# Two buffers for pair sums, one count for each attention chunk, and an attention gate whose steps stand at other tiles

## The chip, the cores and the metric

The kernel runs on one core of a Trainium2 chip. Its time is the device time of one execution in microseconds. Before the change it is 3131.88 us (median of 3 runs, 3129.5 to 3142.95).

## The reference, cut to what matters

Four graph layers stand one behind the other on 4096 nodes with 128 features, each followed by `x = layernorm(x + layer(x))`. The first three (message passing with small networks, a gated unit, and a normalised two-sided convolution) multiply the whole adjacency matrix several times. The change touches the fourth, a graph attention with 4 heads of 32 channels:

```python
attn = jnp.einsum('nhc,mhc->hnm', q, k) / np.float32(np.sqrt(C))
mask = adj == 0.0
neg = jnp.where(mask[None], -jnp.inf, attn)
m = jnp.max(neg, axis=-1, keepdims=True)
e = jnp.where(mask[None], 0.0, jnp.exp(neg - m))      # where a row is not empty
denom = jnp.sum(e, axis=-1, keepdims=True)
out = jnp.einsum('hnm,mhc->hnc', e / denom, v)
x_r = x @ Ws + bs
beta = jax.nn.sigmoid(jnp.concatenate([out, x_r, out - x_r], axis=-1) @ Wb)
return beta * x_r + (1.0 - beta) * out
```

## The kernel before

The kernel has two parts. Part one holds the first three layers and is not touched, but for the place of some bias rows in SBUF. Part two is the attention. Queries are cut into 8 chunks of 512, keys into 32 tiles of 128, so there are 256 tiles of work, written out in the order (chunk c, tile t).

In one tile TensorE computes four score blocks of 128 keys x 512 queries (`score`, L1106: a matmul adds the mask, L1113, a second adds the scores, L1115). ScalarE takes the exponential of each into one of four slots of `E` (L1011). A tile later TensorE multiplies the four blocks by the values (`sum_values`, L1124). Between these, TensorE works through "side" items of four PSUM banks: for the next chunk it needs the row maxima, so it also computes plain scores in the other orientation (128 "score" items a chunk, L1082, 4 in an even tile and 5 in an odd one, in tiles 0 to 29), and VectorE reduces each with the mask (L1253). `side_order` (L775) is the list of them; it also holds the queries of the chunk after next, the transposed maxima ("maximum", L1050) and three items of the chunk just finished: "xr", "turn" and "rest". All engines follow this one list.

VectorE makes the masks. At the head of each even tile it turns two raw tiles into `mask_t` (L1225) and one raw block into `mask_q` (L1232); SyncE loads both raw buffers over its own queue, and issues the next load when the mask before it has been made.

The denominators are summed by GpSimd. For each pair q of tiles (16 a chunk) it adds two slots of `E` in two halves of 128x1024 (L935) into `E_pair`, and for pairs 1 to 14 it starts a DMA that adds `E_pair` onto `E_sum` (L940, `accum_op=ALU.add`). Pair 0 is written straight into `E_sum`, and pair 15 stays in `E_pair`. There is one `E_pair`, so the add of pair q waits for the DMA of pair q-1 of the same half (`sum_in`). ScalarE may write a slot of `E` again only when its pair has been added (L1008): the exponentials of tile 2q+4 wait for pair q. GpSimd's add also waits for VectorE's two masks of tile 2q+2 (L933, L934).

In the next chunk, `count(c, 0)` at the end of tile 1 multiplies the 16 blocks of `E_sum` by a column of ones (L1146), `count(c, 1)` at the end of tile 3 does it with `E_pair`, and `gate_parts` (L1155, L1159) follows it. GpSimd's pair 0 waits for the first count and pair 1 for the second. VectorE then takes the finished chunk through its gate: `divide` in tile 6 (L1318 to L1327), the "turn" item and `mix` in tile 8 (L1332, L1335), "rest" and the statistics in tile 10, `finish_norm` in tile 14 (L142). `divide` and `finish_norm` stand behind the masks of their tiles, and `mix` inside the items of tile 8. In the last chunk VectorE sums the exponentials itself (`add_last`, L1353).

Of the kernel before, what the change touches and what calls it, by code (L numbers as in the profile page):

```python
# [19 lines left out]
ALU = mybir.AluOpType  # L20
ACT = mybir.ActivationFunctionType
AX = mybir.AxisListType

P = 128
# [30 lines left out]
(RUV3, RVU3, RBV, RBS, RWX, RWD) = range(6)  # L55
# [22 lines left out]
def graph_kernel(nc, x, adj, adj_t, weights, bias_cols, bias_rows, wq_rep, wk, bq_rep, bk_col,  # L78
                 wv, ws_perm, wb_cols, out):
    ctx = ExitStack()  # L80
    with ctx:
# [14 lines left out]
        rows = sb("rows", [P, 6, D])  # L96
# [53 lines left out]
        with part:  # L150

            agg = sb("agg", [P, 2, PAIR], where=part)
            U = sb("U", [P, NT, D], where=part)
# [119 lines left out]
            with nc.Block() as block:  # L273
# [77 lines left out]
                def _(act):  # L351
                    def load_constant(i):

                        dst, src = ((w_sb[:, :, :], weights), (cols[:, :], bias_cols),
                                    *((rows[:, r, :], bias_rows[r].partition_broadcast(P)) for r in range(6)),
# [181 lines left out]
                def _(dve):  # L537
                    chain = Chain(dve, dve_chain)

                    def constants():  # L540
# [19 lines left out]
                        chain.link(nc.vector.tensor_tensor(rows[:, RWX, :], rows[:, RWX, :], rows[:, RWD, :],  # L560
                                                           ALU.subtract))
                        for g, of in enumerate((ws_sb[:, :], rows[:, RBS, :])):
                            chain.link(nc.vector.tensor_tensor(rows[:, RWD, :], of, rows[:, RWX, :], ALU.mult))
                            chain.link(nc.vector.tensor_reduce(gate_x[:, g:g + 1], rows[:, RWD, :], AX.X, ALU.add))
# [39 lines left out]
                    def tail(h, before, last, k, step):  # L604
# [8 lines left out]
                        if last < GRU and step == 8:  # L613
# [4 lines left out]
                                rows[:, r3:r3 + 1, :].broadcast_to([P, PT, D]), ALU.add).then_inc(pre_ready, 1)  # L618
# [71 lines left out]
        E_pair = sb("E_pair", [P, HEADS * CHUNK])  # L690
# [58 lines left out]
        MOVED = PAIRS - 2  # L749
# [8 lines left out]
        XR_AT, GATE_AT, TURN_AT, REST_AT, NORM_AT, STORE_AT = 6, 7, 8, 10, 14, 18  # L758
        QUERY_AT = (15, 17, 19, 21)
# [11 lines left out]
        den_cols = (slice(0, 16), slice(16, 32))  # L771
        part_cols = slice(32, 48)
        gate_x_cols = slice(48, 52)

        def side_order(c):  # L775
# [15 lines left out]
            if c + 1 < NC:  # L791
                t = 0
                for tile in range(QT):
# [5 lines left out]
                    order[t + 2].insert(0, ("maximum", c + 1, tile))  # L799
# [40 lines left out]
        with nc.Block() as block:  # L840
# [67 lines left out]
            def _(pool):  # L908
# [8 lines left out]

                for c in range(NC - 1):
                    for q in range(PAIRS):
                        if c > 0 and 2 * q == REST_AT + 2:  # L920
                            rsqrt(pool, LAST_NORMS + 2 + c - 1, QT)
                        for hp in range(2):
                            part_ = slice(2 * hp * CHUNK, 2 * (hp + 1) * CHUNK)

                            pool.wait_ge(exp_done, HEADS * (NT * c + 2 * q + 1) + 2 * hp + 2)
                            if q == 0 and c > 0:
                                pool.wait_ge(counted, 2 * (c - 1) + 1)
                            elif q == 1 and c > 0:
                                pool.wait_ge(counted, 2 * c)
                            elif q > 1:  # L930
                                pool.wait_ge(sum_in[hp], 16 * (MOVED * c + q - 1))

                            pool.wait_ge(mask_t_ready, PAIRS * c + q + 3)  # L933
                            pool.wait_ge(mask_q_ready, min(QUARTERS * (c + 1) + q + 4, QUARTERS * NC))  # L934
                            pool.tensor_tensor((E_pair if q else E_sum)[:, part_], E[:, q % 2, part_],  # L935
                                               E[:, 2 + q % 2, part_], ALU.add).then_inc(pair_added, 1)
                            if 1 <= q <= MOVED:

                                pool.wait_ge(pair_added, 2 * (PAIRS * c + q) + hp + 1)
                                pool.dma_start(E_sum[:, part_], E_pair[:, part_], accum_op=ALU.add)\  # L940
                                    .then_inc(sum_in[hp], 16)
# [85 lines left out]
            def _(pe):  # L1027
# [101 lines left out]
                def count(c, part):  # L1129


                    if part == 0:
# [327 lines left out]
```

## Time and profile before

| | |
|---|---|
| median of 3 runs | 3131.88 us |
| profiled execution | 3144.0 us, its span 3142.2 us |
| part two, chunks 0 to 7 | 1828.2 to 3142.2 us of the span |
| busy: PE, DVE, ACT, POOL | 93%, 80%, 55%, 51% of the span |
| mean granted TensorE clock | 0.947 |

PE is TensorE, PEld its weight loads, DVE VectorE, ACT ScalarE, POOL GpSimd, SP SyncE. Busy shares are means over the whole span. The granted clock is a share of 2.4 GHz; the profile shows it at 1.0 or at 0.5. A chunk is taken to begin where its first exponential starts, and a tile likewise.

### The profile page before, as it was taken

Reading aid. Unit: us, or ns where it says so; the run is one execution under the profiler, and the core shown is the slowest. Engines: PE = TensorE matmul, PEld = TensorE weight load, DVE = VectorE, ACT = ScalarE, POOL = GpSimd, SP = SyncE. Lnnn points to the kernel's source line nnn. Section 1 sums busy time; section 2 is a strip of 40 time slices with the busy share of each in tenths; the row PEclk is TensorE's granted clock in tenths of the full one; section 3 lists DMA queues with packets and bytes.
Section 4 is the critical chain, followed back from the end, with each engine's and each line's share of the span. In section 5 each row is a group of like instructions: output and inputs, shape, how many; then the busy total and the mean of one; then the engine's idle time right before and its main releaser. Section 6 shows DMA issues by size and latency. Waiting matters only on the chain. (4 is left out here: it accounts for less than half of the span.)

```text
span 3142.2 us, 38484 instructions
## 1 busy us (share of the span) xinstructions
PE 2915.7 (93%) x12987; PEld 1894.2 (60%) x13088; DVE 2507.8 (80%) x3698; ACT 1721.5 (55%) x1869; POOL 1596.3 (51%) x971
## 2 busy tenths in 40 slices
PE   8999999999999998989987888999898989998998
PEld 6778877787777766678875443434343443434443
DVE  6988887888888977788888988586868787677857
ACT  5666666666665566667653144454544445353544
POOL 3555554554554434256544036565665656575720
PEclk9999999999999999999997789898999999899989
DMA  9999998999988787689985468686877879596931
GB/s 376 346 344 349 347 330 318 346 337 333 345 319 318 283 296 256 241 294 358 353 296 174 124 181 202 161 206 171 205 183 186 202 174 218 146 221 154 215 83 48
DMA packets 169837, 788.57 MB, mean 251 GB/s; under 512 B 17841, under 2 KB 23729, under 8 KB 104113
## 3 DMA queue, kind: packets, MB, share of 16 engines
q1 hardware_dynamic: 139296, 681.63, 60.8%
q0 software_dynamic: 28224, 102.77, 17.6%
q8 instruction: 103, 1.69, 0.2%
q10 hardware_dynamic: 2128, 1.78, 0.2%
q14 instruction: 86, 0.70, 0.1%
HBM read 674.96 MB, written 2.10 MB: 215 GB/s over the span
## 5 line engine op out<-in xcount | busy, mean ns | idle before, releaser
L572 DVE TENSOR_TENSOR adj_lo<-raw,adj_hi 128x2048 fp32r<-128x2048 f32 x512 | 1197.1, 2357 | 238.0 <-ACT adj_hi L373 235.9
L373 ACT ACTIVATE adj_hi<-raw 128x2048 fp32r<-128x2048 f32 x512 | 978.7, 1916 | 482.2 <-DMA raw<-adj_t_dram 317.2
L1011 ACT ACTIVATE E<-psum 128x512 f32<-128x512 f32 x1024 | 578.6, 596 | 656.8 <-PE psum L1115 562.2
L1253 DVE CUSTOM_DVE_ANT_0 masked<-psum,mask_q 128x512 bf16<-128x512 f32 x896 | 572.2, 686 | 211.7 <-PE psum L1082 208.2
L935 POOL TENSOR_TENSOR E_pair<-E 128x1024 f32<-128x1024 f32 x210 | 522.8, 2489 | 356.6 <-DMA E_sum<-E_pair 113.4
L453 PE MATMUL psum<-adj_hi,x_hi 128*128 128x512 f32 x2048 | 586.3, 409 | 35.0 <-POOL x_lo L337 19.0
L1115 PE MATMUL psum<-Q,K 98*128 98x512 f32 x1024 | 596.1, 616 | 10.6 <-ACT E L1011 9.5
L460 PE MATMUL psum<-adj_lo,x_hi 128*128 128x512 f32 x2048 | 557.1, 394 | 14.7 <-DVE adj_lo L572 14.5
L456 PE MATMUL psum<-adj_hi,x_lo 128*128 128x512 f32 x2048 | 558.2, 395 | 4.2 <-issue 4.2
L453 PEld LDWEIGHTS psum<-adj_hi,x_hi 128*128 128x128 f32 x2048 | 386.7, 191 | 144.9 <-issue 39.7
L460 PEld LDWEIGHTS psum<-adj_lo,x_hi 128*128 128x128 f32 x2048 | 386.1, 190 | 107.8 <-DVE adj_lo L572 27.4
L456 PEld LDWEIGHTS psum<-adj_hi,x_lo 128*128 128x128 f32 x2048 | 391.4, 191 | 88.6 <-issue 4.6
L1113 PE MATMUL psum<-mask_t,ident_b 128*128 128x512 bf16 x923 | 378.3, 410 | 33.4 <-ACT E L1011 33.2
L1082 PE MATMUL psum<-K,Q 96*128 96x512 f32 x896 | 366.1, 455 | 41.6 <-DVE maxima L1253 35.3
L335 POOL CAST x_hi<-U 128x256 fp32r<-128x256 f32 x128 | 192.5, 1504 | 331.9 <-PE psum L460 330.3
L1082 PEld LDWEIGHTS psum<-K,Q 96*128 96x128 f32 x896 | 170.0, 200 | 263.2 <-DVE maxima L1253 183.3
L1113 PEld LDWEIGHTS psum<-mask_t,ident_b 128*128 128x128 bf16 x1024 | 105.1, 103 | 352.0 <-issue 184.9
L1124 PE MATMUL psum<-E,values 128*32 128x512 f32 x2048 | 283.7, 627 | 0.0
L335 POOL CAST x_hi<-V 128x256 fp32r<-128x256 f32 x96 | 133.7, 1392 | 273.5 <-PE psum L460 273.5
L337 POOL TENSOR_TENSOR x_lo<-U,x_hi 128x256 fp32r<-128x256 f32 x128 | 215.6, 1684 | 18.8 <-POOL x_hi L335 0.4
L1115 PEld LDWEIGHTS psum<-Q,K 98*128 98x128 f32 x1024 | 218.2, 213 | 0.1
L940 POOL DMA_DIRECT2D E_sum<-E_pair x196 | 180.5, 921 | 70.8 <-POOL E_pair L935 70.8
(154 smaller groups left out, 2234.4 us busy)
## 6 DMA issues: line engine op xcount, KB each, us to landing
raw<-adj_t_dram SPq DMA_DIRECT2D x448, 1024.0 KB, 7.0
E_sum<-E_pair POOLq DMA_DIRECT2D x196, 512.0 KB, 5.6
raw<-adj_dram SPq DMA_DIRECT2D x64, 1024.0 KB, 5.8
raw_q<-adj_dram SPq DMA_DIRECT2D x128, 512.0 KB, 5.6
raw_t<-adj_t_dram SPq DMA_DIRECT2D x128, 512.0 KB, 4.7
K<-E SPq DMA_DIRECT2D x96, 64.0 KB, 2.0
out_dram<-y SPq DMA_DIRECT2D x8, 256.0 KB, 5.9
w_sb<-weights_dram ACTq DMA_DIRECT2D x1, 960.0 KB, 8.8
```

The lines of the kernel that those rows point to most:

```text
L335: pool.tensor_copy(x_hi[:, slots, :], source[:, n:n + 2, :]).then_inc(stage_hi, 1)
L373: act.activation(adj_hi[:, slot, :], raw[:, slot, :], ACT.Copy, **sums)\
L453: nc.tensor.matmul(accumulator(hs, b), x_hi[:, slot, :], adj_hi[:, slot, b * BANK:(b + 1) * BANK], start=first, stop=False)
L456: nc.tensor.matmul(accumulator(hs, b), x_lo[:, slot, :], adj_hi[:, slot, b * BANK:(b + 1) * BANK], start=False, stop=False)
L460: mm = nc.tensor.matmul(accumulator(hs, b), x_hi[:, slot, :], adj_lo[:, slot, b * BANK:(b + 1) * BANK], start=False, stop=final)
L572: nc.vector.tensor_tensor(adj_lo[:, slot, :], raw[:, slot, :], adj_hi[:, slot, :].bitcast(F32), ALU.subtract)\
L935: pool.tensor_tensor((E_pair if q else E_sum)[:, part_], E[:, q % 2, part_], E[:, 2 + q % 2, part_], ALU.add).then_inc(pair_added, 1)
L1011: act.activation(E[:, exp_slot(t), h * CHUNK:(h + 1) * CHUNK], bank(h % 2), ACT.Exp)\
L1082: mm = nc.tensor.matmul(dst, Q[0:96, c % 3, h, t * P:(t + 1) * P], K[0:96, h, kc * CHUNK:(kc + 1) * CHUNK], start=True, stop=True)
L1113: nc.tensor.matmul(bank(h % 2), ident_b[:, :], mask_t[:, (t // 2) % 2, t % 2, :], start=True, stop=False)
L1115: nc.tensor.matmul(bank(h % 2), K[0:98, h, t * P:(t + 1) * P], Q[0:98, c % 3, h, :], start=False, stop=True).then_inc(scores_done, 1)
L1253: nc.vector.tensor_tensor_reduce(out=masked[:, number % 2, :], in0=src, in1=mask_q[:, at:at + CHUNK], scale=1.0, scalar=FLOOR, op0=ALU.add ...
```

## The change

`E_pair` becomes two buffers, used in turn. All 16 pairs go to `E_sum` by DMA: pair 0 is copied, pairs 1 to 15 are added onto it. Pairs 0 and 1 are added into the two buffers without waiting for a count; their four DMAs are issued behind both, once the count of the chunk before has read `E_sum`. There is one count a chunk, in tile 4, and `gate_parts` follows it. On VectorE `divide` (tile 6), `mix` (tile 10, no longer inside "turn") and `finish_norm` (tile 16) stand ahead of the masks of their tiles; "xr", "turn" and "rest" are in tiles 5, 7 and 11; the queries move from tiles 15 to 21 to tiles 19 to 25; the first three "maximum" items of a chunk come two tiles later. Four bias rows that only part one uses move to memory that part two reuses, which makes room for the second buffer. The last chunk sums into `E_pair[0]`.

```diff
-        E_pair = sb("E_pair", [P, HEADS * CHUNK])
+        E_pair = sb("E_pair", [P, 2, HEADS * CHUNK])
-        XR_AT, GATE_AT, TURN_AT, REST_AT, NORM_AT, STORE_AT = 6, 7, 8, 10, 14, 18
-        QUERY_AT = (15, 17, 19, 21)
+        COUNT_AT, XR_AT, DIVIDE_AT, GATE_AT, TURN_AT, MIX_AT, REST_AT, NORM_AT, STORE_AT = 4, 5, 6, 7, 7, 10, 11, 16, 18
+        QUERY_AT = (19, 21, 23, 25)
...
-                    order[t + 2].insert(0, ("maximum", c + 1, tile))
+                    order[t + 4 if tile < QT - 1 else t + 2].insert(0, ("maximum", c + 1, tile))
...
+                def add_pair(c, q, hp):
+                    part_ = slice(2 * hp * CHUNK, 2 * (hp + 1) * CHUNK)
+                    pool.wait_ge(exp_done, HEADS * (NT * c + 2 * q + 1) + 2 * hp + 2)
+                    at_least(pool, sum_in[hp], 16 * (PAIRS * c + q - 1))
+                    pool.wait_ge(mask_t_ready, PAIRS * c + q + 3)
+                    pool.wait_ge(mask_q_ready, min(QUARTERS * (c + 1) + q + 4, QUARTERS * NC))
+                    pool.tensor_tensor(E_pair[:, q % 2, part_], E[:, q % 2, part_], E[:, 2 + q % 2, part_], ALU.add)\
+                        .then_inc(pair_added, 1)
+                def move_pair(c, q, hp):
+                    part_ = slice(2 * hp * CHUNK, 2 * (hp + 1) * CHUNK)
+                    pool.wait_ge(pair_added, 2 * (PAIRS * c + q) + hp + 1)
+                    if q == 0:
+                        at_least(pool, counted, c)
+                        pool.dma_start(E_sum[:, part_], E_pair[:, 0, part_]).then_inc(sum_in[hp], 16)
+                    else:
+                        pool.wait_ge(sum_in[hp], 16 * (PAIRS * c + q))
+                        pool.dma_start(E_sum[:, part_], E_pair[:, q % 2, part_], accum_op=ALU.add)\
+                            .then_inc(sum_in[hp], 16)
...
                         for hp in range(2):
+                            add_pair(c, q, hp)
+                            if q > 1:
+                                move_pair(c, q, hp)
+                        if q == 1:
+                            for early in range(2):
+                                for hp in range(2):
+                                    move_pair(c, early, hp)
...
-                        if c > 0 and t in (1, 3):
-                            count(c - 1, t // 2)
-                        if c > 0 and t == 3:
+                        if c > 0 and t == COUNT_AT:
+                            count(c - 1)
                             gate_parts(c - 1)
...
+                        if c > 0 and t == DIVIDE_AT:
+                            divide(c - 1)
+                        if c > 0 and t == MIX_AT:
+                            mix(c - 1)
+                        if c > 0 and t == NORM_AT:
+                            finish_norm(c - 1)
                         if t % 2 == 0 and t + 2 < NT:
                             make_mask_t(c, t // 2 + 1)
...
-                        if c > 0 and t == XR_AT:
-                            divide(c - 1)
-                        if c > 0 and t == NORM_AT:
-                            finish_norm(c - 1)
```

## Rows read from the trace of the kernel before

**Rows 1.** The chain that ended last, on the page: shares of the span.
```profile
PE 18%; DMA 9%; issue 7%; DVE 6%; POOL 6%; ACT 1%; POOLq 0%; DVEq 0%; ACTq 0%
```

**Rows 2.** Windows, chunks 0, 5: stretch, length, busy us by engine, clock, DMA share, GB/s.
```profile
1828.20:1981.90 153.70, 141.20 (x646) 60.41 (x657) 119.86 (x304) 77.11 (x136) 94.27 (x56) 0.95 0.82 203
...
2661.00:2828.80 167.80, 155.27 (x749) 73.94 (x761) 126.83 (x333) 78.82 (x140) 103.40 (x61) 0.94 0.76 186
```

**Rows 3.** Windows, chunk 5: tiles 1-2; 3-4; 5-8; 9; 15; 16-25; 26-31.
```profile
2665.00:2682.10 17.10, 15.10 (x74) 9.44 (x74) 7.67 (x23) 4.66 (x8) 9.59 (x4) 0.80 0.47 139
2682.10:2698.70 16.60, 16.60 (x90) 10.97 (x90) 7.14 (x21) 4.67 (x8) 6.51 (x4) 0.79 0.46 115
2698.70:2717.60 18.90, 17.92 (x92) 8.30 (x94) 17.18 (x45) 9.55 (x19) 8.33 (x5) 1.00 0.59 139
2717.60:2728.40 10.80, 6.48 (x27) 2.71 (x26) 9.32 (x18) 2.88 (x6) 4.69 (x4) 0.84 0.69 166
...
2749.70:2756.90 7.20, 5.07 (x24) 1.89 (x23) 7.04 (x21) 2.97 (x5) 5.25 (x4) 1.00 1.02 269
2756.90:2800.80 43.90, 43.90 (x214) 19.24 (x218) 36.20 (x103) 26.04 (x46) 29.74 (x18) 1.00 0.94 228
2800.80:2828.80 28.00, 25.33 (x117) 10.43 (x119) 19.49 (x49) 13.95 (x26) 20.46 (x12) 0.94 0.85 199
```

**Rows 4.** The chain in order of time, chunk 3: start, us, link; undisturbed tiles.
```profile
2443.86 1.00 PE psum L1124 x8
...
2448.09 1.00 PE psum L1124 x8
...
2452.08 1.00 PE psum L1124 x8
```

**Rows 5.** Windows, chunk 7, tiles 1 and 2.
```profile
2999.30:3014.90 15.60, 14.45 (x65) 8.45 (x64) 5.49 (x5) 4.54 (x9) 4.37 (x2) 0.67 0.32 79
```

**Rows 6.** Timeline of PE at both counts of chunk 3: start, us, instruction, idle before it.
```profile
2330.73 6.25 PE L1146 MATMUL psum<-ones,E_sum 128*128 128x1 f32 x32 [2.38 <-DMA E_sum<-E_pair]
...
2347.28 3.63 PE L1146 MATMUL psum<-ones,E_pair 128*128 128x1 f32 x32
...
2351.66 1.55 PE L1159 MATMUL psum<-gate_x,V 128*128 128x1 f32 x8
```

**Rows 7.** Lines L1321 and L1332: count, then ns min/median/max, first and last start.
```profile
L1321 DVE SCALAR_TENSOR_TENSOR denoms<-denoms x8: 174/2254/2257, 2028.6 to 3131.2; 128x16 f32<-128x16 f32 x8
...
L1332 DVE TENSOR_TENSOR xr<-xr,att x8: 691/2466/2470, 2039.7 to 3132.9; 128x512 f32<-128x512 f32 x8
```

**Rows 8.** Timeline of DVE: two gate steps in chunk 3, and at the kernel's end.
```profile
2380.41 3.91 DVE L1335 SCALAR_TENSOR_TENSOR att<-xr,beta,att 128x128 f32<-128x128 f32 x4
...
2410.57 3.28 DVE L142 TENSOR_SCALAR y<-y,norm_mv,norm_rstd 128x128 f32<-128x128 f32 x4 [0.90 <-POOL norm_rstd L135]
...
3133.65 1.14 DVE L1335 SCALAR_TENSOR_TENSOR att<-xr,beta,att 128x128 f32<-128x128 f32 x4
...
3138.50 1.11 DVE L142 TENSOR_SCALAR y<-y,norm_mv,norm_rstd 128x128 f32<-128x128 f32 x4 [1.12 <-POOL norm_rstd L135]
```

**Rows 9.** Timeline of POOL, chunk 3: one pair, its first add and second DMA.
```profile
2430.34 2.37 POOL L935 TENSOR_TENSOR E_pair<-E 128x1024 f32<-128x1024 f32 x1 [1.38 <-ACT E L1011]
...
2436.70 0.87 POOL L940 DMA_DIRECT2D E_sum<-E_pair  x1 [0.38 <-POOL E_pair L935]
```

**Rows 10.** Waits, the whole span: who waited for whom, us in total, times, longest.
```profile
POOL E_pair L935 <- DMA E_sum<-E_pair: 113.4, 57, 5.1
...
ACT E L1011 <- POOL E_pair L935: 77.6, 30, 5.6
```

**Rows 11.** Landing times of L940's DMAs; windows of chunk 3 and chunk 0.
```profile
DMA to landing us min/median/max: 4.5/5.6/10.1
...
2431.00:2439.20 8.20, 8.20 (x40) 3.60 (x38) 6.33 (x18) 4.69 (x9) 5.90 (x5) 1.00 1.01 245
...
1890.70:1928.30 37.60, 33.12 (x149) 13.81 (x150) 30.83 (x71) 18.25 (x33) 25.26 (x15) 0.95 0.80 186
```

More of the change, by code:

```diff
@@ L53 @@
 (BUV1, BUV2, BVU1, BVU2, BMSG, BIR, BIZ, BIN, BHR, BHZ, BHN) = range(11)
-(RUV3, RVU3, RBV, RBS, RWX, RWD) = range(6)
+(RBV, RBS) = range(2)
+(RUV3, RVU3, RWX, RWD) = range(4)
 CONSTANTS = 15
@@ L95, in graph_kernel @@
         minus_half = sb("minus_half", [P, PT])
-        rows = sb("rows", [P, 6, D])
+        rows = sb("rows", [P, 2, D])
         wq_sb = sb("wq_sb", [P, HEADS, 3 * C])
@@ L152, in graph_kernel @@
             agg = sb("agg", [P, 2, PAIR], where=part)
+            rows_1 = sb("rows_1", [P, 4, D], where=part)
             U = sb("U", [P, NT, D], where=part)
@@ L354, in load_constant @@
                         dst, src = ((w_sb[:, :, :], weights), (cols[:, :], bias_cols),
-                                    *((rows[:, r, :], bias_rows[r].partition_broadcast(P)) for r in range(6)),
+                                    *((rows[:, r, :], bias_rows[r].partition_broadcast(P)) for r in range(2)),
+                                    *((rows_1[:, r, :], bias_rows[2 + r].partition_broadcast(P)) for r in range(4)),
                                     (wq_sb[:, :, :], wq_rep), (wk_sb[:, :], wk), (bq_sb[:, :], bq_rep),
@@ L617, in tail @@
                                 per_tile(pre[:, :]), per_tile(scratch(before, k)),
-                                rows[:, r3:r3 + 1, :].broadcast_to([P, PT, D]), ALU.add).then_inc(pre_ready, 1)
+                                rows_1[:, r3:r3 + 1, :].broadcast_to([P, PT, D]), ALU.add).then_inc(pre_ready, 1)
                             dve.wait_ge(pre_ready, pair + 1)
@@ L748, in graph_kernel @@
         PAIRS = NT // 2
-        MOVED = PAIRS - 2
         QUARTERS = QT * 4
@@ L918, in _ @@
                 for c in range(NC - 1):
                     for q in range(PAIRS):
-                        if c > 0 and 2 * q == REST_AT + 2:
+                        if c > 0 and 2 * q == REST_AT + 1:
                             rsqrt(pool, LAST_NORMS + 2 + c - 1, QT)
                         for hp in range(2):
[L923 to L941, printed above, removed]
@@ L1191, in _ @@
                 side(("xr", NC - 1))
-                count(NC - 1, 0)
+                count(NC - 1)
                 gate_parts(NC - 1)
@@ L1404, in _ @@
                 divide(NC - 1)
-                sides([("turn", NC - 1), ("rest", NC - 1)])
+                sides([("turn", NC - 1)])
+                mix(NC - 1)
+                sides([("rest", NC - 1)])
                 finish_norm(NC - 1)
```

52 lines of the change are left out of this document (23 added, 29 removed).

## The prediction, made before the changed kernel was built or run

> **What bounds the kernel now.** I read the chain of waits first. Its shares add up to less than half of the span, because part one hands over between engines too often to be followed, but it holds two strange members: DMA with 9% and GpSimd with 6%, though neither computes anything that is large [rows 1]. So I cut part two into chunks and a chunk into tiles. Chunk 5 stands for chunks 1 to 6, which last 167.6, 170.8, 172.8, 167.9, 167.8 and 167.1 us; chunk 0 lasts 153.7 [rows 2].
>
> TensorE is the bound. In chunk 5 it is busy for 155.3 of 167.8 us at a mean clock of 0.94 [rows 2], and in tiles 16 to 25 it is busy for all 43.9 us at full clock [rows 3]. Undisturbed tiles follow each other by 4.23 (odd) and 3.99 us (even) [rows 4], 8.22 a pair of tiles. Tiles 30 and 31 have no side scores; the 22 tiles of chunk 7 without them take 3.36 us each. So 30 tiles of 4.11 and two of 3.36 make 130 us, and the rest of the 167.8 is what the change can reach.
>
> Where it sits is seen in the tiles of chunk 5 [rows 3], beside 8.2 a pair: tiles 1-2 17.1 us, 3-4 16.6, 5-8 18.9 (for 16.4), tile 9 10.8 (for 4.2), tile 15 7.2 (for 4.2), 26-31 28.0 (for 23.2). There are three kinds. Counts: 32 records of a one-column matmul, 3.63 us at full clock, 6.25 when the clock has fallen behind a wait of 2.38 [rows 6]. The clock is at its lower level (1.2 of 2.4 GHz) for part of the stretch behind either count, hence the means of 0.80 and 0.79 [rows 3]. Gate steps: one subtraction takes 2.47 us at the median and 0.69 at best, one 16-column instruction 2.25 and 0.17 [rows 7], four others 3.91 against 1.14 and 3.28 against 1.11 [rows 8]; the best cases are those in which GpSimd adds nothing. TensorE waits for VectorE's side banks meanwhile: 6.5 of 10.8 us busy in tile 9. And GpSimd's lateness: its adds wait 113 us for the DMAs out of the single buffer, and the exponentials wait 78 us for the adds [rows 10].
>
> **The change, part by part,** for a chunk of 1 to 6.
>
> (a) The count at tile 1 goes. Tiles 1-2 take 17.1 us here, 17.8, 14.7, 19.0, 14.8 and 14.1 in the others, mean 16.3; without the count 8.2. That is -8.0. The one that stays moves to tile 4. It waits for the last DMA of E_sum, and that is issued about 7 us into the chunk and lands by 13 (5.6 us, at most 10.1 [rows 11]), while tile 4 ends at 20.5: 7 us of slack. Its price is that of tiles 3-4 now: 16.6 - 8.2 = 8.4, of which 3.6 are the count, 2.4 gate_parts (from the end of the count to the end of [rows 6]'s last row) and the rest the lower clock. It is 0 by difference; if the count itself ran at the lower clock, +2.6 (6.25 - 3.63). Bounds for (a): -8.6 and -5.4.
>
> (b) `divide` ahead of the masks. GpSimd's pair 2 waits for those masks, so nothing of it can run yet; 2.25 becomes 0.17, less 2.1 us on VectorE. Of tiles 5-8's 2.5 us over, "xr" and "turn" keep 1.2. So -1.3, between 0 and -2.
>
> (c) `mix` in tile 10 ahead of the masks. In steady tiles GpSimd is done with a pair 7.2 us after it begins [rows 9] and begins the next only with the next masks, 8.2 later: about 1 us free, and the step itself holds the masks back. 6.4 us become 0.69 + 1.14 = 1.8. Tile 9 has 10.8 - 4.2 = 6.6 over; TensorE runs up to four side banks ahead, so the 1.8 costs it 0.5 at most. -6.0, between -6.6 and, if only half of it leaves GpSimd's adds, -3.
>
> (d) `finish_norm` likewise: 3.28 becomes 1.11, and the wait of 0.9 for the square root goes, as it stands two tiles later. Tile 15 has 3.0 over here (3.1 to 4.3 in the others): -2.8, between -1.3 and -3.1.
>
> (e) Two buffers. GpSimd's cycle is now add, start, landing, about 2.7 + 5.6 = 8.3 us a pair, and 10.7 when a landing takes 8, against TensorE's 8.2. With two buffers it is the larger of 7.2 [rows 9] and one landing. So the lateness goes: tiles 26-31 are 4.9 over in the mean of six chunks, tile 0 1.5. -6.4. At worst, 0.
>
> (f) What is late next: the DMAs. In two tiles 2 loads and 2 moves of 512 KB must pass, 2.10 MB. In the undisturbed window they get 245 GB/s at a share of 1.01 [rows 11]: 8.56 us, more than 8.22. Tiles 3 to 27 are then paced by them, +0.34 on 12.5 pairs: +4.3. The bounds are 0 and +15 (222 GB/s, the lowest undisturbed window: 9.46 a pair). Four moves more a chunk (32 for 28) fall into tiles 5 to 7, where the share is 0.59 [rows 3]: nothing.
>
> (g) The new queue on GpSimd. The moves of pairs 0 and 1 wait for the count, until about 24 us; two landings, one behind the other, free GpSimd at 32. Its next add waits for exponentials and masks of tiles 5 and 6, at about 34, because TensorE stood still for the count. 0; if landings take 8, +3. The masks stand behind the moved steps by 1 to 2 us; SP's loads and pair 2's, 4's and 7's adds wait with them, but the exponentials need the pairs only two tiles later. 0.
>
> Extra transposes, queries and "maximum" items only change places: 0. The same for the bias rows.
>
> Sum: -8.0 - 1.3 - 6.0 - 2.8 - 6.4 + 4.3 = -20.2, six chunks -121. Chunk 7 has no side scores and an idle GpSimd: only (a), 15.6 us [rows 5] against 6.7, -9. Chunk 0 has no counts: 153.7 us [rows 2] against 130 + 4 of queries and maxima + 4.3 (f), and here (g) costs: the two early pairs' landings come in a row without a pause of TensorE, about +4. So 142, -11. In all -141 on the profiled 3144.0: 3003. The median of the runs is 0.9961 of the profiled execution, so 2992.
>
> As a check from the other side: chunk 5's 155.3 us busy at 0.94 are 146 at full clock, less 3.6 for one count, plus 3.4 of lower clock behind the other and (f)'s 4.3, give 150; 167.8 - 20.2 is 148.
>
> A rule on (b) to (d): the Trainium skill, page "SBUF — State Buffer", section "Who interferes with whom", says that a VectorE instruction with two SBUF inputs and a GpSimd instruction that reads SBUF take a shared pair of ports in turn, each for its whole length. [Rows 7] agree: 0.17 us becomes 2.25, an add's length. By it, whoever begins first wins, so a step saves only if GpSimd is really done; that is the third rival.
>
> **The rivals.**
>
> Second, the DMAs bind harder. In chunk 0 they move only 186 GB/s at a share of 0.80 [rows 11]. At 222 GB/s all of tiles 8 to 31 take 12 x 9.46: +11 a chunk against (f) (12 x 0.9), so -9 for six chunks, -9 for chunk 7, 0 for chunk 0: -63, 3081, scaled 3069; half of that excess gives 3031. For: a share of 1.01. Against: six chunks hold 8.2 for tiles 16-23.
>
> The Trainium skill, page "DMA: Bandwidth & Descriptors", section "Issuing engines are not separate DMA queues", says that transfers of all issuing engines share 16 DMA engines and interleave. By it the moves and loads cannot pass side by side for free, which favours this rival.
>
> Third, GpSimd, now allowed to be late, still adds when VectorE comes to its moved steps. Then (b) to (d) shrink from 10.1 to about 2: +8 x 6 = +48, 3040. For: nothing in the code keeps pair 4's second half from running over tile 10. Against: in [rows 9] it is done in time.
>
> Fourth, slower. Chunk 0, the one chunk without counts, falls to 37.6 us for 7 tiles and more [rows 11]: 186 GB/s, 11.3 a pair. The stop at tile 1 may be what puts the transfers back in step in the others. If all chunks run so from tile 8 on: 12 x 11.3 = 136, with the first eight tiles at 43 that is 179, +10 x 6, chunk 0 +17, chunk 7 -9: +68, 3200 scaled. It makes things slower from 10.5 us a pair (200 GB/s) on. Against: in chunk 0 the share is 0.80, so it is GpSimd's single buffer that waits, and that goes.
>
> Fifth, the change does what it says and something gives it all back, 3130.
>
> **How the numbers follow.** Chances: forecast 0.60, harder DMAs 0.17, late GpSimd 0.11, slower 0.06, nothing 0.06. Faster by over 0.5% (what can be told from no change) 0.88, within 0.5% 0.06, slower 0.06. The terms' favourable bounds, with (f) at 0, sum to -26.7 a chunk: six of them, -9, and -15 for chunk 0 give 2960, scaled 2948; the unfavourable ones, with (f) at its own value, to -5.4: 3106 and 3094. Neither end comes unless every term goes one way, so the range leaves a little off below and reaches above to the second rival and past the third: 2955 to 3070.
>
> **What would show it.** In the changed profile: tiles 1-2 of chunk 5 at 8.2 us and full clock; one 32-record count at the end of tile 4 with no wait ahead of it; L1332 at 0.69 and L1321 at 0.17 in all eight chunks; GpSimd's wait for its DMAs below 30 us and ScalarE's for GpSimd below 10; pairs of steady tiles at 8.5, with a DMA share near 1. A chunk near 149 us. Wrong would be: steady pairs at 9 or more, long gate steps, or the exponentials of tile 8 waiting for pair 2.

## The result, and the profile after

The changed kernel takes 3006.26 us (median of 4 runs, 3004.29 to 3011.52), the kernel before, on the same chip, 3134.78 us (3129.5 to 3142.95). The ratio is 0.959, 95% interval 0.9565 to 0.9616: 4.1% faster. Forecast were 2992 us and a range of 2955 to 3070. The profiled execution took 3006.88 us with a span of 3005.1, so 137.1 us less than the 3144.0 of before; the working had -141.

A total so near says little of its steps. The stretches of a chunk are the same in both kernels if they are cut where the exponentials of a tile start; the table has their mean lengths over chunks 1 to 6, from the starts of ScalarE's exponentials in the two traces, beside what the prediction had for them.

| us a chunk | before | after | measured | predicted |
|---|---|---|---|---|
| tiles 0 to 5 (counts, gate_parts, xr) | 42.9 | 37.4 | -5.5 | -9.5 |
| tiles 6 to 8 (divide) | 14.6 | 13.1 | -1.5 | -1.3 |
| tiles 9, 10 (mix) | 15.2 | 8.2 | -7.0 | -6.0 |
| tiles 11 to 14 | 17.2 | 19.8 | +2.6 | 0 |
| tile 15 (finish_norm) | 7.5 | 4.2 | -3.3 | -2.8 |
| tiles 16 to 31 | 71.6 | 67.8 | -3.8 | -4.9 |
| DMAs pace steady tiles (3 to 27) | | | 0 (see "No moves") | +4.3 |
| chunk | 169.0 | 150.5 | -18.5 | -20.2 |

Six chunks give -111; chunk 0 gives -14.6, chunk 7 -7.2, and part one, which is not changed, -4.4. Together 137.

The windows of chunk 5 by stretch, in the changed kernel (stretch, length, busy us of PE, PEld, DVE, ACT, POOL, granted clock, DMA share, GB/s), are tiles 0-3; 4-5; 9-10; 11-14; 15; 16-25; 26-31:

```profile
2568.80:2587.20 18.40, 16.90 (x84) 7.21 (x82) 15.25 (x38) 9.29 (x18) 14.68 (x9) 1.00 1.04 258
2587.20:2604.60 17.40, 17.40 (x98) 11.90 (x97) 6.99 (x20) 4.72 (x9) 8.00 (x7) 0.80 0.62 176
...
2617.70:2625.90 8.20, 8.20 (x43) 3.60 (x41) 7.77 (x24) 4.55 (x9) 5.59 (x4) 1.00 0.95 238
2625.90:2648.10 22.20, 20.63 (x91) 8.90 (x89) 18.86 (x55) 9.71 (x18) 16.14 (x10) 0.85 0.91 218
2648.10:2652.30 4.20, 4.20 (x23) 1.85 (x21) 3.37 (x14) 2.27 (x4) 3.71 (x3) 1.00 0.91 255
2652.30:2696.30 44.00, 44.00 (x215) 18.94 (x214) 37.48 (x106) 26.11 (x45) 33.43 (x20) 1.00 0.99 237
2696.30:2719.90 23.60, 23.37 (x124) 10.09 (x123) 17.68 (x51) 14.63 (x26) 17.41 (x11) 1.00 1.02 237
```

They answer to [rows 3]. In tiles 9, 10 and 15, where TensorE stood still before, its busy time is the length, and the clock is 1.00. Tiles 26 to 31 fell from 28.0 to 23.6. Two stretches still hold idle TensorE: tiles 0-3 (16.9 of 18.4) and 11-14 (20.6 of 22.2, at a clock of 0.85). Chunk 5 is the longest of the six in tiles 11-14; the others take 19.3 us. Tiles 1-2 of this chunk take 9.6 us, where 8.2 was forecast.

The gate's instructions in the changed kernel (count, ns min/median/max, first and last start), which answer to [rows 7, 8]:

```profile
L1325 DVE SCALAR_TENSOR_TENSOR denoms<-denoms x8: 174/175/177, 2002.0 to 2994.1; 128x16 f32<-128x16 f32 x8
...
L1337 DVE TENSOR_TENSOR xr<-xr,att x8: 689/898/926, 2019.1 to 2995.8; 128x512 f32<-128x512 f32 x8
...
L1340 DVE SCALAR_TENSOR_TENSOR att<-xr,beta,att x32: 342/346/354, 2020.0 to 2997.3; 128x128 f32<-128x128 f32 x32
```

L1325 is short in all eight chunks now, where the median was 2.25 us, and so are all 32 instructions of L1340. The subtraction takes 0.90 us at the median, against 2.47: short, though not the 0.69 forecast.

The waits over the whole span (who waited for whom, us, times, longest) and the landing times of GpSimd's moves:

```profile
POOL E_sum L938 <- DMA E_sum<-E_pair: 122.0, 67, 3.8
...
ACT E L1022 <- POOL E_pair L927: 56.9, 30, 4.5
...
DMA to landing us min/median/max: 4.5/7.3/9.7
```

Against [rows 10, 11] the wait for the DMAs has not gone. It has moved from the add to the start of the next move (L938), and ScalarE's wait for GpSimd is 56.9 us, for 77.6. Forecast were below 30 and below 10. A landing takes 7.3 us at the median where it took 5.6.

The shares of the chain that ended last, on the page, which answer to [rows 1]:

```profile
PE 14%; DMA 13%; issue 8%; DVE 5%; POOL 3%; ACT 1%; POOLq 0%; DVEq 0%; ACTq 0%
```

DMA has risen from 9% to 13%. The experiment without moves shows that this wait is harmless in steady tiles.

### The profile page after: what moved, and what is told of

Read it like the earlier page. It is cut to its first block and busy times, and to the rows that moved or that the text cites. A ratio compares the mean times of both kernels' runs of the same rounds, so it can differ in the third digit from the quotient of the medians.

```text
span 3005.1 us, 38374 instructions
## 1 busy us (share of the span) xinstructions
PE 2846.2 (95%) x12864; PEld 1857.3 (62%) x12864; DVE 2487.9 (83%) x3691; ACT 1719.4 (57%) x1869; POOL 1602.7 (53%) x999
## 5 line engine op out<-in xcount | busy, mean ns | idle before, releaser
L927 POOL TENSOR_TENSOR E_pair<-E 128x1024 f32<-128x1024 f32 x224 | 576.6, 2585 | 221.7 <-ACT E L1022 130.7
L1126 PE MATMUL psum<-Q,K 98*128 98x512 f32 x1024 | 577.2, 597 | 0.0
L464 PE MATMUL psum<-adj_lo,x_hi 128*128 128x512 f32 x2048 | 556.8, 394 | 17.2 <-DVE adj_lo L576 17.2
L1124 PE MATMUL psum<-mask_t,ident_b 128*128 128x512 bf16 x1024 | 408.8, 399 | 24.9 <-ACT E L1022 23.9
L1093 PE MATMUL psum<-K,Q 96*128 96x512 f32 x896 | 352.2, 442 | 14.4 <-DVE maxima L1261 13.5
L338 POOL CAST x_hi<-U 128x256 fp32r<-128x256 f32 x128 | 172.4, 1347 | 343.6 <-PE psum L464 342.2
L1093 PEld LDWEIGHTS psum<-K,Q 96*128 96x128 f32 x896 | 163.8, 193 | 224.7 <-DVE maxima L1261 152.4
L938 POOL DMA_DIRECT2D E_sum<-E_pair x210 | 189.2, 901 | 190.2 <-DMA E_sum<-E_pair 122.0
L1135 PE MATMUL psum<-E,values 128*32 128x512 f32 x2048 | 274.4, 608 | 0.0
L340 POOL TENSOR_TENSOR x_lo<-U,x_hi 128x256 fp32r<-128x256 f32 x128 | 225.3, 1760 | 18.8 <-POOL x_hi L338 0.4
L1126 PEld LDWEIGHTS psum<-Q,K 98*128 98x128 f32 x1024 | 211.4, 206 | 0.5 <-issue 0.3
```

Source lines behind the costliest of these rows:

```text
L464: mm = nc.tensor.matmul(accumulator(hs, b), x_hi[:, slot, :], adj_lo[:, slot, b * BANK:(b + 1) * BANK], start=False, stop=final)
L927: pool.tensor_tensor(E_pair[:, q % 2, part_], E[:, q % 2, part_], E[:, 2 + q % 2, part_], ALU.add)\
L1093: mm = nc.tensor.matmul(dst, Q[0:96, c % 3, h, t * P:(t + 1) * P], K[0:96, h, kc * CHUNK:(kc + 1) * CHUNK], start=True, stop=True)
L1124: nc.tensor.matmul(bank(h % 2), ident_b[:, :], mask_t[:, (t // 2) % 2, t % 2, :], start=True, stop=False)
L1126: nc.tensor.matmul(bank(h % 2), K[0:98, h, t * P:(t + 1) * P], Q[0:98, c % 3, h, :], start=False, stop=True).then_inc(scores_done, 1)
L1135: mm = nc.tensor.matmul(bank(OUT_BANK)[h * C:(h + 1) * C, :], values[:, t, h * C:(h + 1) * C], E[:, exp_slot(t), h * CHUNK:(h + 1) * CHUNK ...
```

## The experiments

Ratios are to the kernel before on the same chip in the same rounds, with their 95% intervals. Between experiments only ratios and stretches are compared, as the chips differ (3134.78 to 3144.14 us for the kernel before). All stretch lengths below are means over chunks 1 to 6, worked out as in the table above.

**One buffer's wait with two buffers.** From pair 2 on the add of pair q waits for the move of pair q-1, as it had to with one buffer; the rest is the changed kernel. (A move is a DMA of half a pair onto `E_sum`.)

```diff
-                    at_least(pool, sum_in[hp], 16 * (PAIRS * c + q - 1))
+                    at_least(pool, sum_in[hp], 16 * (PAIRS * c + (q if q > 1 else 0)))
```

> The changed kernel, but from pair 2 on the add of pair q waits for the DMA of pair q-1 of its half, as with one buffer. Theory A (the second buffer's share is its own: chunk 0's 14.5 us, tiles 26-31's 4.5 us a chunk and little else): 3006 + 42 = 3048. Rival B (a late GpSimd also meets the moved gate steps, so they grow long again): 3065 or more, with L1337 near 2.4 us. Rival C (the second buffer gives nothing, because the DMAs at a share near 1 set the pace): 3010.

3085.34 us, ratio 0.984 (0.9785 to 0.9896). A chunk takes 162.2 us, 11.7 more than in the changed kernel. The mix step stays short (0.92 us), so the loss is not in the gate: tiles 16 to 25 take 50.3 us (44.2 in the changed kernel) and tiles 26 to 31 28.0 (23.6). Its waits:

```profile
ACT E L1022 <- POOL E_pair L927: 186.9, 73, 5.7
...
POOL E_pair L927 <- DMA E_sum<-E_pair: 164.9, 75, 4.9
```

The size is that of B and the mechanism is neither. The second buffer is worth 79 us (3085.34 less 3006.26): 70 in chunks 1 to 6, where its term had 38 (6 x 6.4), and 14.4 in chunk 0, where the prediction had 11; chunk 7 gives 2 back. With short gate steps a single buffer makes steady tiles late, which it hardly did in the kernel before (43.5 us for tiles 16 to 25).

**The gate's steps back in their old places.** Changed kernel, with the step numbers 6, 8, 10, 14, `mix` in the "turn" item, and `divide` and `finish_norm` behind the masks.

```diff
-        COUNT_AT, XR_AT, DIVIDE_AT, GATE_AT, TURN_AT, MIX_AT, REST_AT, NORM_AT, STORE_AT = 4, 5, 6, 7, 7, 10, 11, 16, 18
+        COUNT_AT, XR_AT, DIVIDE_AT, GATE_AT, TURN_AT, MIX_AT, REST_AT, NORM_AT, STORE_AT = 4, 6, 6, 7, 8, 8, 10, 14, 18
...
+                        mix(item[1])
```

> The changed kernel with the gate's steps where they were: xr and divide in tile 6 and finish_norm in tile 14 behind the masks, mix within turn in tile 8, rest in tile 10. Theory A (the moved steps save tiles 6 to 15's 9.2 us in each of six chunks): 3006 + 55 = 3061, long steps back at 2.25 and 2.47 us. Rival B (with the second buffer GpSimd's adds would no longer meet them, or VectorE has room for them): 3030 or less.

3063.6 us, ratio 0.9774 (0.9723 to 0.9824): theory A to 3 us, but not by its sum. A had tiles 6 to 15 at 9.2 us a chunk; they are 13.3 longer than in the changed kernel, and other tiles give 3.9 of it back.

Tiles 9 and 10 take 16.8 us (8.2 in the changed kernel, 15.2 before); the subtraction takes 2.47. Tile 15 takes 11.9 us, more than the 7.5 of the kernel before: with two buffers `finish_norm` meets more of GpSimd's adds. VectorE in chunk 3, where the same four instructions took 3.28 us [rows 8]:

```profile
2367.82 6.07 DVE L144 TENSOR_SCALAR y<-y,norm_mv,norm_rstd 128x128 f32<-128x128 f32 x4 [0.92 <-POOL norm_rstd L137]
```

`divide` is a miss of theory A. Though it stands behind the masks again, its instruction is short in all eight chunks, and tiles 6 to 8 take 13.1 us as in the changed kernel (14.6 before):

```profile
L1326 DVE SCALAR_TENSOR_TENSOR denoms<-denoms x8: 174/176/176, 2006.9 to 3050.9; 128x16 f32<-128x16 f32 x8
```

Tiles 16 to 31 are about as good as in the changed kernel (67.0, 67.8). Tiles 0 to 5 take 34.3 us here, 8.6 less than before, where (a) and (e) had 9.5 together. In the changed kernel they take 37.4: with the gate's steps moved, 3.1 us of this come back, of which some 0.6 are the "xr" item in tile 5.

**The gate's steps alone.** The kernel before with the new places of the gate's steps, the maxima and the queries only.

```diff
-        XR_AT, GATE_AT, TURN_AT, REST_AT, NORM_AT, STORE_AT = 6, 7, 8, 10, 14, 18
-        QUERY_AT = (15, 17, 19, 21)
+        XR_AT, DIVIDE_AT, GATE_AT, TURN_AT, MIX_AT, REST_AT, NORM_AT, STORE_AT = 5, 6, 7, 7, 10, 11, 16, 18
+        QUERY_AT = (19, 21, 23, 25)
```

> The kernel before with nothing but the new places of the gate's steps, maxima and queries; one buffer, two counts. Theory A (the parts add up): 3134 - 55 = 3079. Rival B (with one buffer GpSimd is late and its adds meet the steps in their new places too): 3105 or more, with L1333 still near 2.4 us in most chunks.

3121.69 us, ratio 0.9954 (0.9928 to 0.998): 15 us, where (b) to (d) sum to 61 (6 x 10.1). The steps are short (`mix` 0.85 us), and tiles 9-10 and 15 take 8.2 and 4.2 us, as in the changed kernel. But tiles 16 to 25 take 50.9 us where they took 43.5. Their window in chunk 5, and the waits of the whole span:

```profile
2738.70:2791.50 52.80, 47.80 (x215) 20.25 (x214) 40.69 (x104) 26.00 (x46) 35.93 (x21) 0.94 0.89 213
```

```profile
POOL E_pair L935 <- DMA E_sum<-E_pair: 165.0, 77, 4.5
...
ACT E L1011 <- POOL E_pair L935: 141.4, 54, 5.2
```

TensorE is busy for 47.8 of 52.8 us where it had no gap in [rows 3]; ScalarE's wait for GpSimd has grown from 77.6 us [rows 10] to 141.4. The time saved in tiles 9 to 15 is given back behind them. The reading is that GpSimd, while TensorE stood still there and no new exponentials came, caught up with its landings; the kernels without moves, further down, test it. So the halves of the change alone give -15 (this kernel) and -73 (the one before it), and both give -128.5: 40 us lie in their being together. By stretches of chunks 1 to 6 this is 6.8 us a chunk in tiles 16 to 25, which the second buffer keeps on time, and 5.9 in tiles 9, 10 and 15, where the old places cost more beside two buffers; the other stretches, and chunk 0, give a part of it back.

**A second count that does nothing.** Changed kernel plus 16 one-column matmuls (32 records in the profile, as a count has) at the end of tile 1, which wait for nothing.

```diff
+                        if c > 0 and t == 1:
+                            idle_count()
```

> The changed kernel plus 16 one-column matmuls of the count's shape at the end of tile 1 of chunks 1 to 7, on constant data, waiting for nothing, read by nobody. Theory A (the count's price is its own time at full clock, 3.6 us, the rest of the 8 was the wait ahead of it): 3006 + 25 = 3031. Rival B (such a row of small matmuls also brings the granted clock down behind it, as in tiles 3-4 of the kernel before, some 8 us each): 3006 + 56 = 3062.

3029.34 us, ratio 0.9662 (0.9612 to 0.9711), 23 us more than the changed kernel for seven idle counts: 3.3 each. A had 3031 and B, with a fallen clock behind each, 3062. Tiles 0 to 3 go from 19.2 to 22.7. A count with no wait ahead of it costs about its own length. The old first count cost 8.0; that the remainder was its wait [rows 6] and the lower clock behind it is a reading, not shown by a run of its own.

**No moves.** Changed kernel without the DMAs of pairs 2 to 15. GpSimd's adds stay, but the denominators lack these pairs, and no add or move waits for their landings.

```diff
                             add_pair(c, q, hp)
-                            if q > 1:
-                                move_pair(c, q, hp)
```

> The changed kernel without the DMAs of pairs 2 to 15 (the adds stay, the denominators lack these pairs): 196 of 224 moves of 512 KB are gone, and no add or move waits for a landing. Theory A (what is left of the DMAs' cost is the landings that GpSimd stands behind: tiles 0-3 with 2.8 us a chunk over, chunk 0's 5 us in tiles 6-11, the lower clock ahead of some counts): 3006 - 30 = 2976, steady pairs of tiles unchanged at 8.2. Rival B (the transfers themselves pace the steady tiles, as step (f) of the prediction had it): tiles 16-25 get faster too, below 2960. Rival C (all of it is hidden): 3000 or more.

2986.76 us, ratio 0.9493 (0.9473 to 0.9513), one hundredth below the changed kernel's. A had 2976, so the gain is 20 us and not 30. A chunk takes 145.9 us for 150.5. Windows of a steady pair of tiles in chunk 5, first without the moves, then in the changed kernel:

```profile
2650.00:2658.20 8.20, 8.20 (x41) 3.56 (x41) 6.63 (x18) 5.16 (x9) 3.60 (x3) 1.00 0.29 94
```

```profile
2655.00:2663.20 8.20, 8.20 (x48) 3.88 (x44) 7.81 (x24) 4.92 (x10) 7.03 (x5) 1.00 1.04 261
```

94 GB/s at a share of 0.29, or 261 GB/s at 1.04: TensorE takes 8.20 us for the two tiles in both. The DMA engines do not pace steady tiles, and B falls. What the landings cost is most of all in tiles 0 to 3: 16.4 us without them, 19.2 with them; tiles 11 to 14 are 1.9 us shorter, tiles 4 to 8 1.5. In return tiles 16 to 25 are 1.4 us longer without the moves (45.6); VectorE is busy for 40.06 us in that stretch of chunk 5, against 37.48 (x106) in the window of the result section, with nearly the same instructions:

```profile
2637.60:2683.80 46.20, 44.70 (x211) 18.93 (x213) 40.06 (x108) 26.14 (x46) 23.53 (x10) 1.00 0.36 120
```

**Both adds ahead of both moves.** GpSimd's queue was: add of the first half, its move (which waits for the landing before it), add of the second half, its move.

```diff
                             add_pair(c, q, hp)
+                        for hp in range(2):
                             if q > 1:
                                 move_pair(c, q, hp)
```

> The changed kernel, but GpSimd adds both halves of a pair before it starts their two DMAs, so the second half's add no longer stands behind the landing of the first half's move of the pair before. All DMAs stay. Theory A (the exponentials wait because GpSimd is stuck in its queue behind a landing, not because bytes are late): about 3006 - 25 = 2981, tiles 0-3 near 17 us. Rival B (the moves start later by an add and the lateness comes back through the buffers): 3003 to 3012.

3022.02 us, ratio 0.9612 (0.9583 to 0.9641): no gain on 0.959, where A had 2981. The place was right: tiles 0 to 3 fall to 16.7 us and ScalarE's wait for GpSimd to 19.5. Two other stretches lose it again. The last landing comes when it came before, 21.2 us into the chunk in the mean of six, and the count now wants it earlier: it waits in all six, and five of the six then take 4.4 to 6.3 us where a count at full clock takes 3.63 (tiles 4-5 20.4 us for 18.2). The timeline of PE in chunk 2:

```profile
2149.88 4.42 PE L1155 MATMUL psum<-ones,E_sum 128*128 128x1 f32 x32 [1.67 <-DMA E_sum<-E_pair]
```

And in tiles 16 to 25 (46.6 us for 44.2) VectorE is held up. Most of it is in tile 23, which takes 7.1 us for 5.3. Timeline of POOL, DVE and PE there, in chunk 2, the longest case:

```profile
2239.00 4.99 POOL L927 TENSOR_TENSOR E_pair<-E 128x1024 f32<-128x1024 f32 x2
...
2239.64 4.39 DVE L1309 SCALAR_TENSOR_TENSOR spread<-row_max 128x4 fp32r<-128x4 f32 x1
2244.06 0.17 DVE L1311 SCALAR_TENSOR_TENSOR spread<-row_max,spread 128x4 f32<-128x4 f32 x1
...
2244.96 0.79 PE L1094 MATMUL psum<-K,Q 96*128 96x512 f32 x1 [2.64 <-DVE maxima L1262]
```

An instruction of four columns begins 0.64 us after the two adds and ends with the second; TensorE stands still for 2.64 us. In chunks 1 and 3 the same instruction takes 3.9 us in the same way. But in chunks 4 and 5 it gets through between two adds that also follow each other at once, and the next instruction waits for the second add. Chunk 4:

```profile
2542.43 4.68 POOL L927 TENSOR_TENSOR E_pair<-E 128x1024 f32<-128x1024 f32 x2 [2.09 <-ACT E L1023]
...
2543.73 1.10 DVE L1309 SCALAR_TENSOR_TENSOR spread<-row_max 128x4 fp32r<-128x4 f32 x1
2544.86 2.28 DVE L1311 SCALAR_TENSOR_TENSOR spread<-row_max,spread 128x4 f32<-128x4 f32 x1
```

In the changed kernel, with the moves between the adds, it takes 2.61 us at most. The Trainium skill, page "SBUF — State Buffer", section "Who interferes with whom", says that a VectorE instruction with two SBUF inputs (L1309 reads `row_max` twice) contends with a GpSimd instruction that reads SBUF, and that what begins first holds the ports for its length. The rows agree as far as one add goes: 1.10 us in chunk 4 is the rest of the first. What decides whether the instruction gets in between the two or waits 4.39 us for both, no run here shows.

**The layernorm's statistics a tile later.** `norm_begin` goes from behind the "rest" item of tile 11 to the head of tile 12, ahead of the masks.

```diff
-                        dve.wait_ge(side_read, number + 1)
-                        norm_begin(chain, QT, y)
+                def statistics(c):
+                    dve.wait_ge(side_read, number_of["rest", c] + 1)
+                    norm_begin(chain, QT, y)
...
+                        if c > 0 and t == REST_AT + 1:
+                            statistics(c - 1)
```

> The changed kernel with the statistics behind rest taken out of tile 11 and put at the head of tile 12, ahead of the masks. Theory A (tile 12 has 2.2 us over because one of these instructions waits 1.3 us for GpSimd's add, while VectorE also carries rest): 3006 - 13 = 2993, tile 12 near 4.3. Rival B (VectorE's load in tiles 11 and 12 is what counts, not the meeting): 3006, tile 12 as before.

2997.41 us, ratio 0.9532 (0.9507 to 0.9557), and the fastest complete kernel of this case. In chunks 1 to 6, the group of VectorE's L131 (count, busy, mean ns, idle before), first in the changed kernel, then here:

```profile
L131 DVE TENSOR_SCALAR norm_ve<-norm_mv 128x4 f32<-128x4 f32 x6 | 8.8, 1459 | 0.2
```

```profile
L131 DVE TENSOR_SCALAR norm_ve<-norm_mv 128x4 f32<-128x4 f32 x6 | 1.0, 169 | 0.2
```

Tile 12 goes from 6.2 us (9.1 in chunk 5) to 3.99, the chunk from 150.5 to 148.5. A had 2993. Tiles 11 to 14 fall from 19.8 to 17.6: these 2.2 us are most of the +2.6 that the prediction had at 0.

**Both of these together, and the adds first only at the end.** The first joins the last two edits; the second takes the statistics edit and puts both adds first in pairs 14 and 15 alone, the pairs that meet tiles 0 to 3.

> Both edits of the two kernels ahead: if each holds and they add up, 3006 - 38 = 2968; if one of them is given back by the other, no lower than the better of the two.

> The kernel with the statistics ahead, and in pairs 14 and 15 both adds ahead of both DMAs. Theory A (the stall in tiles 0 to 2 is GpSimd standing behind a landing with an add queued; elsewhere the DMA between two adds lets VectorE's small steps through): tiles 0-3 from 18.5 to 17, 6 us less than the kernel with the statistics ahead alone. Rival B (the last landings then come later and the count waits, as with adds first everywhere): equal or slower.

Ratios 0.9644 (0.9628 to 0.966), 3032.89 us, and 0.9599 (0.9583 to 0.9616), 3013.17 us. Both lose what the statistics alone gained. In the second, tiles 0 to 3 take 17.4 us (18.5 with the statistics edit alone) and tiles 4-5 20.6 (18.6); the wait of the count for the last landing is in its list:

```profile
PE psum L1157 <- DMA E_sum<-E_pair: 10.7, 7, 1.9
```

All seven counts wait. In the mean of chunks 1 to 6 the last landing comes 22.2 us into the chunk, for 21.2 with the statistics edit alone. Its move starts at the same time (13.5 and 13.3), but the first half's starts 1.4 us later and so closer to it. This is rival B. In the changed kernel the stop in tiles 0 to 3 is a part of the time in which the landings come to the count at tile 4. Taking it away makes those tiles shorter and the landings no earlier.

**The moves left out of the kernel before, and of the gate's steps alone.** Pairs 2 to 14 are added and not moved, with one `E_pair`; again the denominators lack them. The edit that both kernels have:

```diff
-                                pool.wait_ge(sum_in[hp], 16 * (MOVED * c + q - 1))
+                                pool.wait_ge(sum_in[hp], 16 * (c + 1))
...
-                            if 1 <= q <= MOVED:
+                            if q == 1:
```

> The kernel before without the DMAs of pairs 2 to 14 (the denominators lack them): one buffer, but no landing to wait for. Gate steps in their old places. Expected 3065: chunk 0 gains 15, the other six 9 each (tiles 26-31, tile 0, the count's wait for the last landing). It is the base for the next kernel.

> The kernel with the gate's steps alone moved, again without the DMAs of pairs 2 to 14. Theory A (the steps are worth 9 us a chunk, and in the kernel with one buffer GpSimd, late behind its landings, took it back in tiles 16-25): 3065 - 55 = 3010. Rival B (the moved steps are worth only what they gave alone, 15 us, whatever GpSimd waits for): 3050.

3080.33 us, ratio 0.9808 (0.9785 to 0.9831), and 3021.9 us, ratio 0.9631 (0.961 to 0.9651); 3065 and 3010 were expected, and rival B had 3050 for the second. Where there are no landings to wait for, the same gate edit is worth 58 us; with them and one buffer it was worth 15. Tiles 16 to 25 show the wait for the landings: the edit adds 1.7 us to them here (45.6) and 7.3 there (50.9), 34 us over six chunks. This bears out the reading of the third experiment by removing the cause it names. Not all 43 us are that cause: tile 15 gives 16 of them, since the old place of `finish_norm` costs more without the moves (10.6 us for 7.5), and the rest of the kernel takes 7 away.

**The changed kernel once more**, on the chip of these last runs.

> The changed kernel itself, to compare with the others of this call on one chip: ratio 0.959 to the kernel before.

3013.67 us, ratio 0.9598 (0.9576 to 0.962), a chunk 150.4 us. It repeats 0.959, and its interval does not touch that of the statistics edit. The stretches repeat less well than the total: tiles 0 to 5 take 36.0 us (37.4 in the first trace), tiles 11 to 14 21.0 (19.8), as tile 12 takes 9.1 us in three of its six chunks; the other stretches agree within 0.1. So a difference of 1 us in these two can be chance.

## Why the prediction was right, and where its steps were wrong

The direction and the total held. The total came out near because (b) to (e) each came within about 1 us, and because two costs that it missed, 4.0 and 2.6 us a chunk, stand against one of 4.3 that never came (2.6 and 3.8 in the repeat). That they cancel is luck. Some figures of the working do not come out of it: 3003 scaled is 2991, the bound of -8.6 in (a) and the unfavourable total of 3106 have no sum behind them, and tiles 16 to 23 of chunk 5 took 8.75 us a pair before (35.0 in all, three queries in them), not 8.2. None of them changes the account.

(a) Mis-sized, and its slack was not there. It had tiles 0 to 5 at -9.5 with the 1.5 of (e); they gave -5.5. The price of the remaining count holds where nothing stops ahead of it: without moves, tiles 4-5 take 17.35 us, 9.1 over 8.2, of which some 0.6 is the "xr" item that moved there; forecast 8.4. In the changed kernel TensorE stops in tiles 0 to 3 (19.2 for 16.4 us), and in chunks 1, 3 and 4 the count then takes 4.9 to 5.1 us. Tiles 0-3 of chunk 4 by windows, then the counts of chunks 1, 4 and 5 in PE's timeline:

```profile
2415.60:2436.60 21.00, 18.30 (x83) 7.51 (x81) 13.13 (x39) 9.26 (x18) 15.48 (x9) 0.92 0.93 223
```

```profile
1985.49 4.86 PE L1154 MATMUL psum<-ones,E_sum 128*128 128x1 f32 x32
...
2439.92 5.14 PE L1154 MATMUL psum<-ones,E_sum 128*128 128x1 f32 x32
...
2590.54 3.63 PE L1154 MATMUL psum<-ones,E_sum 128*128 128x1 f32 x32
```

In chunk 4 the clock in the window ahead has already fallen (0.92), and 5.14 us against 3.63 is the lower clock, which the step kept as a bound (+2.6) and took at 0.

No count waits for its last landing, but that is close, and not by 7 us. The step had this move issued 7 us into the chunk and landed by 13. That is the time of pair 14's, the last one of the kernel before (landed 8.9 to 12.2 us into the chunk); the change also moves pair 15. Its move is issued 12.7 to 14.2 us into the chunk and lands at 20.3 to 22.3, and the count starts at 21.4 to 24.4. In chunk 1, the issue of that move and its landing time:

```profile
L938 POOL DMA_DIRECT2D E_sum<-E_pair x1: 883/883/883, 1976.7 to 1976.7; - x1
...
DMA to landing us min/median/max: 8.6/8.6/8.6
```

It lands at 1985.3 us, 0.2 ahead of the count. This is one reason why the edits that took the stop out of tiles 0 to 3 gained nothing.

What stops tiles 0 to 3 is the step that the prediction left out: the order of GpSimd's queue. Its timeline at the start of chunk 4, then ScalarE's:

```profile
2420.80 0.88 POOL L938 DMA_DIRECT2D E_sum<-E_pair  x1 [1.66 <-DMA E_sum<-E_pair]
2421.41 2.69 POOL L927 TENSOR_TENSOR E_pair<-E 128x1024 f32<-128x1024 f32 x1
2426.10 0.87 POOL L938 DMA_DIRECT2D E_sum<-E_pair  x1 [2.00 <-DVE mask_t L1233]
2426.80 2.57 POOL L927 TENSOR_TENSOR E_pair<-E 128x1024 f32<-128x1024 f32 x1
```

```profile
2429.45 1.08 ACT L1022 ACTIVATE E<-psum 128x512 f32<-128x512 f32 x2 [3.53 <-POOL E_pair L927]
```

A move starts only when the one before it of the same half has landed, and the second half's add stands behind it in the queue. The second buffer frees the add of its wait, but the move in between waits instead, for 1.66 and 2.00 us here (the mask named as releaser of the second is not what a move waits for; its semaphores are the add's and the landing's). So the add of 2426.80 is late, and ScalarE waits 3.53 us for its slot. Putting both adds first took tiles 0 to 3 to 16.7 us, which shows this cause. The prediction asked for the landing only what the add waits for, and not what stands behind the move in the queue.

(b), (c), (d) Right in size: -1.5, -7.0 and -3.3, for -1.3, -6.0 and -2.8, with short instructions in every chunk, so the third rival, GpSimd adding when the moved steps come, did not happen; `mix` still overlaps a little of an add (0.90 for 0.69 us). For (c) and (d) the cause holds too: back in their old places they are long again and cost 8.5 and 7.7 us a chunk. The cause of (b) holds for the gate's steps alone (the instruction is short, tiles 6 to 8 take 13.3 us for 14.6), but beside the other half of the change its new place gives nothing: behind the masks the instruction is as short. (d) took all of tile 15's 3.0 us over for `finish_norm`; some 0.6 of them were the query item that stood there and moved away. In the trace of before the odd tiles 17, 19 and 21, each with a query, take 4.8 us, and an odd tile without one 4.2.

What the steps' sizes left out is that most of this is kept only beside the second buffer, as the third experiment and the two without moves show. The prediction added terms that need each other, and its sum held because both were made.

(e) Right in size, but the row that was to show it didn't come: tiles 26 to 31 gave -4.5 us, for -4.9, though GpSimd's wait for its landings is 122 us, for 113. It is now a wait with slack in steady tiles, and costs at the chunk's edge. "GpSimd's lateness goes" failed there.

(f) Wrong. Steady pairs take 8.20 us, not 8.56, and the DMA engines carry 261 GB/s in one. The step took a share of 1.01 in [rows 11] for an engine at its limit and divided the bytes by that window's 245 GB/s. Leaving two thirds of the bytes out changes nothing in those tiles. The rival of harder DMAs and the slower one, which rest on the same reading of chunk 0, fall with it. That chunk's 186 GB/s came from GpSimd's single buffer: it takes 153.8 us before, 139.2 with two buffers (141.7 in the repeat), and 153.6 when two buffers wait as one. A landing is slower than before (7.3 for 5.6 us), and the DMAs cost time by when they land and not by pacing the tiles; why the landing is slower no run shows.

(g) The early moves do nothing bad in chunks 1 to 6: tiles 6 to 8 are 13.1 us, 0.9 over three undisturbed tiles. In chunk 0 they are 15.1, 2.9 over, where 4 was forecast. As a whole chunk 0 takes 139.2 us for a forecast of 142, since (f)'s 4.3 did not come there either.

A step was missing for "rest", which went from tile 10 to 11 with the statistics behind it. The timeline of DVE, at its end, in chunk 4:

```profile
2481.61 1.48 DVE L131 TENSOR_SCALAR norm_ve<-norm_mv 128x4 f32<-128x4 f32 x1
```

An instruction of 0.17 us waits here for GpSimd's add; the masks and everything else of tile 12 stand behind it. It cost 2.2 us in most chunks and 5 in some, and the experiment on it won them back. The prediction listed the steps named in the diff and not what an item carries with it.

Of the 1.1 us by which tiles 16 to 31 fell short of their term, some 0.6 are a query item: four stand in tiles 16 to 25 now, three before, where the prediction put the queries' new places at 0. The moved "maximum" items were put at 0 too, but their VectorE instruction now meets GpSimd's adds. Before and after, as count, ns min/median/max, first and last start:

```profile
L1302 DVE SCALAR_TENSOR_TENSOR spread<-row_max x32: 165/167/1699, 1813.7 to 2983.3; 128x4 fp32r<-128x4 f32 x32
```

```profile
L1308 DVE SCALAR_TENSOR_TENSOR spread<-row_max x32: 166/911/2609, 1809.3 to 2857.6; 128x4 fp32r<-128x4 f32 x32
```

Behind its longest cases tile 23 takes 5.3 us in the mean, where 4.8 is a tile with a query; that it accounts for the rest was not tested. The 4.4 us in part one are no effect: over all traces of this case, whose part one differs at most in the place of the bias rows, part two begins between 1820.6 and 1832.1 us, and in the repeat of the changed kernel at 1827.5, where before it was 1828.2.

What stays open: why a landing takes longer in the changed kernel, and how much of the stop at tiles 0 to 3 can be taken away when the last landing, 20.3 us or more into the chunk, sets the count.

## What to carry to other kernels

Before a second buffer is priced, the whole queue of the engine that fills it has to be written down: a wait taken from an add can stand again in the DMA start behind it, and hold the next add. If one more transfer is put ahead of a step, the time of its own landing has to be worked out, and not read from the one that was last before. A stop of the bound engine may be what lets another catch up, so two edits that each remove a stop are to be priced together and tried together (here -15 and -73 alone, -128.5 in all). A wait that is long in the list is no cost where the tiles keep their undisturbed length, so the lengths of the stretches are read first.

## What was not expected of the hardware

A DMA share of about 1 in this profile is not a limit of the transfer rate: 245 GB/s at 1.01 in the kernel before, 261 GB/s at 1.04 in the changed one, and 282 GB/s at 1.06 in tiles 0 to 3 of chunk 5 in the statistics edit:

```profile
2569.40:2586.30 16.90, 16.79 (x82) 7.17 (x82) 16.05 (x38) 9.45 (x17) 12.88 (x8) 1.00 1.06 282
```

GpSimd's adds lengthen a small VectorE instruction by very different amounts. One of four columns (L1309) took 4.39 us beside two adds without a pause in one chunk and 1.10 in another, and 0.17 beside none; one of another kind (L131) took 1.48 us beside one add and 0.17 beside none.
